# Transposed row loads by DMA in the expert stage of a decoder layer

**Trace summary.** How to read it: one execution, slowest core, us unless ns; L and a number is a source line. 1 busy time by engine, 2 the same in 40 slices (tenths; PEclk the granted TensorE clock), 3 DMA queues, 4 the chain that set the end, 5 groups by cost and what they waited for, 6 DMA issues and landing times.

```text
span 443.5 us, 9727 instructions
## 1 busy us (share of the span) xinstructions
PE 381.3 (86%) x2955; PEld 214.3 (48%) x2956; DVE 281.0 (63%) x783; ACT 245.4 (55%) x497; POOL 182.1 (41%) x308
## 2 busy tenths in 40 slices
PE   8988999997999899988999797899869999999500
PEld 3534344443344444442445444456537877778400
DVE  6388688879887878761576777667913343444172
ACT  1103477666566566565677767574405655656324
POOL 3634443655463423243011107177702444444443
PEclk9899999998899999996999999899988999999955
DMA  6572036331122212014562213011112222221162
GB/s 208 194 200 70 29 91 196 105 105 41 50 92 60 66 50 85 27 55 107 150 145 89 75 37 95 6 44 42 50 48 56 62 60 60 65 60 36 37 213 72
DMA packets 30751, 36.94 MB, mean 83 GB/s; under 512 B 4701, under 2 KB 24301, under 8 KB 30589
## 3 DMA queue, kind: packets, MB, share of 16 engines
q1 hardware_dynamic: 20856, 24.17, 18.5%
q10 hardware_dynamic: 7589, 7.65, 6.0%
q0 software_dynamic: 2272, 4.69, 3.2%
HBM read 24.55 MB, written 11.77 MB: 82 GB/s over the span
## 4 chain that ended last, share of the span: by engine, by line
PE 57%; DVE 14%; POOL 7%; issue 7%; DMA 7%; ACT 5%; SPq 1%; ACTq 0%; POOLq 0%; DVEq 0%
PE ov L644 7%; DVE neg_max L1391 7%; PE sc L586 7%; PE mT L858 6%; PE st L622 5%; PE sc L843 5%; PE st L843 4%; POOL x_sorted L1663 3%; PE ov L636 3%; ACT probs L963 3%; DMA Q<-q_rows 2%; PE sc L589 2%; PE st L615 2%; PE mT L541 2%; PE tb L678 2%
## 5 line engine op out<-in xcount | busy, mean ns | idle before, releaser
L1391 DVE TENSOR_REDUCE neg_max<-sc 128x1 f32<-128x384 f32 (+4 forms) x240 | 136.9, 595 | 60.5 <-PE sc L589 29.9
L963 ACT ACTIVATE probs<-st 128x512 f32<-128x512 f32 (+1 forms) x176 | 94.0, 559 | 60.4 <-PE st L622 57.8
L1626 POOL TENSOR_SCALAR_AFFINE_SELECT probs<-probs 128x512 f32<-128x512 f32 x64 | 41.3, 646 | 79.2 <-ACT probs L963 78.4
L586 PE MATMUL sc<-K,Q 72*128 72x128 bf16 (+3 forms) x256 | 65.8, 308 | 8.3 <-DVE neg_max L1391 7.1
L622 PE MATMUL st<-Q,K 75*128 75x512 bf16 (+3 forms) x256 | 65.3, 308 | 3.9 <-ACT probs L963 2.9
L1728 POOL DMA_INDIRECT y_pairs<-probs,t_at x39 | 37.4, 960 | 59.3 <-ACT probs L1125 58.7
L958 ACT ACTIVATE probs<-st 77x512 f32<-77x512 f32 x64 | 37.4, 594 | 27.0 <-PE st L617 26.7
L644 PE MATMUL ov<-probs,v_unit 128*32 128x128 f32 (+3 forms) x512 | 47.6, 464 | 1.0 <-POOL probs L1626 1.0
L586 PEld LDWEIGHTS sc<-K,Q 72*128 72x128 bf16 x256 | 20.7, 97 | 52.7 <-DVE neg_max L1391 43.6
L589 PE MATMUL sc<-causal,ident_bf 128*128 128x128 bf16 (+2 forms) x176 | 43.6, 248 | 0.0
L1500 DVE COPY t_at<-early 128x2 uint32<-128x2 uint32 x39 | 7.0, 179 | 55.3 <-PE tb L835 55.3
(11 more groups left out here) (247 smaller groups left out, 690.7 us busy)
## 6 DMA issues: line engine op xcount, KB each, us to landing
Q<-q_rows SPq DMA_DIRECT2D x32, 288.0 KB
early<-x_sorted SPq DMA_DIRECT2D x39, 65.0 KB, 1.8
probs<-y_pairs SPq DMA_DIRECT2D x8, 256.0 KB, 5.1
q_rows<-xparts SPq DMA_DIRECT2D x12, 128.0 KB, 2.8
early<-in_w_gate ACTq DMA_DIRECT2D x2, 748.0 KB, 5.6
early<-in_w_up ACTq DMA_DIRECT2D x2, 748.0 KB, 4.7
k_rows<-parts SPq DMA_DIRECT2D x3, 384.0 KB, 2.9
K<-k_rows SPq DMA_DIRECT2D x16, 72.0 KB
```

The source lines that it names most:

```text
L586: nc.tensor.matmul(bank[:, n * w:(n + 1) * w], Q[0:ROWS, u.k, g, i * P:(i + 1) * P], K[0:ROWS, u.k, 0:w], start=(n == 0), stop=False, skip ...
L963: nc.scalar.activation(probs[:, u.off % 2, a:a + w], bank[:, 0:w], ACT.Exp, scale=float(HD) ** -0.5).then_inc(p_ready, 1)
L1391: nc.vector.tensor_reduce(to, of, AX_X, ALU.max, negate=True).then_inc(s_used, 1)
L1626: pool.affine_select(out=diag, in_=diag, compare_op=ALU.is_ge, fill=0.0, base=0, pattern=[[0, G], [1, P]], channel_multiplier=-1).then_inc ...
```

**Old kernel.**

| | us |
|---|---|
| median of 3 runs | 446.19 (446.1 to 449.98) |
| the profiled execution | 445.27 |
| its span in the trace | 443.5 |
| first load of rows issued (SyncE, L513) | at 325.2 |
| first down product (TensorE, L858) | at 336.00 |
| last down product | at 413.27 |
| busy over the span: TensorE, VectorE, ScalarE, GpSimd | 381.3, 281.0, 245.4, 182.1 |

**Reference program.**

```python
x = layernorm(x + self_attention(x))
x = layernorm(x + cross_attention(x, ctx, mask))
logits = x @ gate_w
top_v, top_i = top_k(logits, 2)
top_p = softmax(top_v)
combine = zeros(T, 8).at[arange(T)[:, None], top_i].add(top_p)
g = einsum('th,ehi->tei', x, Wg)
u = einsum('th,ehi->tei', x, Wu)
d = einsum('tei,eih->teh', silu(g) * u, Wd)
shared = silu(x @ Sg) * (x @ Su) @ Sd
x = layernorm(x + einsum('te,teh->th', combine, d) + shared)
```

**Change tried.** Each tile's high and low half are loaded by a transposing DMA of their own, straight into the layout that the product needs, and number and weight by a third transfer of 8 bytes a row. The row transposes on TensorE and the copy to t_xT are gone, and the hidden product reads the row buffer. A buffer's next load therefore also waits for the hidden product that reads it. The buffers' pitch is 544 bytes instead of 520.

```diff
+ROW_PITCH = 2 * D + 16
...
-        rows = early[:, at:at + ROW_BUFS * half_row].bitcast(BF16).rearrange("p (a n) -> p a n", a=ROW_BUFS)
-        at += ROW_BUFS * half_row
-        t_xT = early[:, at:at + 2 * P].bitcast(BF16).rearrange("p (a n) -> p a n", a=2)
-        at += 2 * P
+        rows = early[:, at:at + ROW_BUFS * ROW_PITCH // 2].bitcast(BF16).rearrange("p (a n) -> p a n", a=ROW_BUFS)
+        at += ROW_BUFS * ROW_PITCH // 2
...
             def load_rows(x):
+                wait_apart(sp, t_gu_ready, x.t - ROW_BUFS + 1, passed)
                 wait_apart(sp, t_xT_out, x.t - ROW_BUFS + 1, passed)
                 at = sp.value_load(tile_row[0:1, bass.ds(x.a * GROUP_N + (x.m + 1), 1)], min_val=0, max_val=E * CAP + (E - 2) * P)
-                sp.dma_start(rows[:, x.n, :].bitcast(I32), x_sorted[bass.ds(at, P), :]).then_inc(row_in[x.n], 16)
+                for m in range(2):
+                    sp.dma_start(rows[:, x.n, m * P:(m + 1) * P], x_sorted[bass.ds(at, P), m * D // 2:(m + 1) * D // 2].bitcast(BF16),
+                                 transpose=True).then_inc(xT_in[x.n], 16)
+                sp.dma_start(rows[:, x.n, 2 * D:ROW].bitcast(I32), x_sorted[bass.ds(at, P), D:ROW // 2]).then_inc(row_in[x.n], 16)
...
-            def transpose_rows(x):
-
-                pe.wait_ge(row_in[x.n], x.turn())
-                wait(pe, t_xT_out, x.t)
-                to = xb[:, 0:P].bitcast(BF16)
-                for m in range(2):
-                    last = nc.tensor.transpose(to[:, m * P:(m + 1) * P], rows[:, x.n, m * D:(m + 1) * D], ident_bf[:, :])
-                last.then_inc(t_xT_ready, 1)
-
             def tile_hidden(x, e):
-                pe.wait_ge(t_xT_out, x.t + 1)
+                pe.wait_ge(xT_in[x.n], 2 * x.turn())
                 wait(pe, t_hid_s, x.t - 1)
                 for m, wt, ends in ((0, w_hi, 0), (0, w_lo, 0), (1, w_hi, 1)):
                     for w, bank in ((0, gb[x.half]), (1, ub[x.half])):
-                        last = nc.tensor.matmul(bank[:, 0:I], t_xT[:, x.half, m * P:(m + 1) * P],
+                        last = nc.tensor.matmul(bank[:, 0:I], rows[:, x.n, m * P:(m + 1) * P],
                                                 wt[:, w, bass.ds(e * I + IS, I)], start=(m == 0 and wt is w_hi), stop=(ends == 1))
...
-                if x.near(1).exists:
-                    transpose_rows(x.near(1))
...
-            transpose_rows(Tile(0, 0))
...
             def tile_in(x):
 
-                dve.wait_ge(t_xT_ready, x.t + 1)
-                wait(dve, t_gu_ready, x.t - 1)
+                dve.wait_ge(row_in[x.n], x.turn())
                 wait(dve, y_stored[x.n], x.turn(1))
-                nc.vector.tensor_copy(t_at[:, x.n, :], rows[:, x.n, 2 * D:ROW].bitcast(U32))
-                nc.vector.tensor_copy(t_xT[:, x.half, :], tb[:, 0:P].bitcast(BF16)).then_inc(t_xT_out, 1)
+                nc.vector.tensor_copy(t_at[:, x.n, :], rows[:, x.n, 2 * D:ROW].bitcast(U32)).then_inc(t_xT_out, 1)
```

More of the change, by code:

```diff
@@ L384, in decoder @@
         row_in = [sem(f"row_in{n}") for n in range(ROW_BUFS)]
+        xT_in = [sem(f"xT_in{n}") for n in range(ROW_BUFS)]
         t_xT_ready, t_xT_out, t_gu_ready, t_silu_s, t_hid_s, t_hT_ready, t_hT_out, t_y_ready, t_y_out = (
```

**Forecast.** SyncE's load issues were to bound the expert stage at 2.35 us a tile: 331.9 + 38 x 2.35 = 421 instead of 414 us for TensorE's end, 7 us later, so 453 us, between 440 and 480.

**After the run.**

| | before | after |
|---|---|---|
| median, us | 446.45 (4 runs) | 525.07 (4 runs) |
| the profiled execution, us | 445.27 | 526.17 |
| its span, us | 443.5 | 524.4 |
| first load of rows issued, at us | 325.2 | 329.7 |
| down product of tile 36 ends on TensorE, at us | 413.95 | 494.07 |

What follows compares the result with a forecast made beforehand.

Steps and rivals of the forecast that it cites:

- Slower, and through SyncE's issues overtaking TensorE's pace: Expert stage: three issues and one more wait a tile make SyncE set the pace; slower by over 1%, chance 0.55.
- the slot, estimated at 2.35 us a tile: SyncE's time per tile in the expert stage, with three load issues; break-even was put at 2.16 us.
- 1.12 us read for one plain load: Interval between SyncE's seven loads issued from 325.2 to 331.9 us, 0.34 us of it the issue itself.
- 0.6 us for each of two added issues: Estimated SyncE time per added issue, with address registers and a transposing issue dearer than a plain one.
- The form of the sum: End of TensorE's work in the expert stage: 331.9 + 38 x 2.35 = 421 us, 38 intervals after the first load.
- the 2.6 us: Time for the last tile's load to issue and land, within the sum for TensorE's end.
- the 4.1 us: Time the last tile takes after its load lands, taken from the kernel before, within the sum.
- 2.03 us a tile: TensorE's pace in the expert stage before the change, read from tile 0 (336.00) to tile 38 (413.27).
- The sum of 421 us: Forecast end of TensorE's work with SyncE setting the pace, instead of 414: 7 us later.
- three plain issues in 1.8 us: SyncE's time per tile at the plain issue's price, 1.12 + 2 x 0.34 us, just under TensorE's pace.
- The other side, 441 us: Transposing transfers issue and land like plain ones, TensorE keeps the pace at about 1.92 us; faster by over 1%: 0.25.
- The gain on TensorE: Row transposes removed from TensorE in the expert stage: 0.11 us a tile, 4.3 us over 39 tiles.

**Why the prediction was wrong.**

The main cause: SyncE issues the loads in order, and a transposing load holds it for 1.13 us where a plain one holds it for 0.34 us. With two of them, a third transfer and the read of the table, SyncE needs 4.12 us a tile, where TensorE needed 2.15 us, and 38 such intervals are nearly the whole stage. With the half loads made plain and nothing else changed, the kernel took 455.29 us instead of 525.07, and the slot was 2.48 us: 38 x 1.64 = 62 of the 70 us. Another 5.9 us are a stage that began earlier.

- Slower, and through SyncE's issues overtaking TensorE's pace: this held. In the chain of waits SyncE's instructions follow one another with no wait for a buffer, and a second read of the table, which moves no data through a queue, added 20 us.
- The step that failed is the slot, estimated at 2.35 us a tile: 1.12 us read for one plain load with all that goes with it, and 0.6 us for each of two added issues (which adds up to 2.32). It was 4.12. The two transposing issues take 1.27 and 1.32 us with their address registers, so 1.4 us of the miss is their price. The third issue, 0.44 us behind two transposing ones instead of a plain load's 0.34, is 0.1 us. The other 0.3 us is the loop: the 1.12 us was read from the first seven loads, which stand ahead of it, and the changed kernel's slot ahead of the loop was only 3.75 us; inside it, with the waits, their counting and the branch, the slot was 4.07.
- The form of the sum held, in part by luck. It counted 38 slots from the first issue, 2.6 us for the last tile to issue and land, and 4.1 us for it on TensorE. With the measured first issue and slot that is 329.7 + 38 x 4.12 + 2.6 + 4.1 = 493, and TensorE ended at 494.07. But the 2.6 us, of which the rows gave only 1.8 for the landing, measured 3.85, from the last tile's first issue at 486.35 to its hidden product at 490.20. And the 4.1 us, measured as 3.88, fits only because TensorE, which had waited 0.73 us for this tile's load and 1.64 us for the one before, ran that stretch at a granted clock of 0.50, its lower level of 1.2 GHz: the same matmuls and transposes took 2.07 us before, at 1.00.
- TensorE's pace was misread as 2.03 us a tile: the down product taken as that of the last of 39 tiles is that of the third from the end, so the 77.27 us from 336.00 to 413.27 are 36 intervals of 2.15 us. The sum of 421 us doesn't use the pace, and three plain issues in 1.8 us would have been under it all the same.
- Even the price taken as the least, three plain issues in 1.8 us, was too low. With plain half loads one issue follows the other after 0.53 us, 0.34 of it the issue and the rest its registers, and the loop's slot was 2.44 us, over TensorE's 2.15. So a transposing load as cheap as a plain one would still have lost: 455.29 us, 1.020 times the kernel before. The other side, 441 us, was not open with three transfers a tile from one engine.
- The range ended at 480 us because it took nearly 1 us as the upper bound of an issue, with no transposing load in the trace to read it from. The base was also taken as known, which left no room for both to be short.
- The gain on TensorE was sized about right and didn't matter: 0.11 us a tile were forecast; with the half loads left out after the sixth tile, a turn of the loop took 12.16 us instead of 12.94, 0.13 us a tile. The change bought that for two issues that cost SyncE about ten times as much each, 1.27 us.
- The Trainium skill's page Advanced Engine Details and Errata, section X-Bar Transpose (TRN2), says that transposing transfers are as fast as regular ones. The trace agrees for the data, which landed 1.2 us after the issue's end, against 1.4 us (1.7 - 0.34) for the same halves loaded plain. It doesn't hold for the issue, 1.13 against 0.34 us, and here the issue set the time.

One thing stays open. The stage began 4.5 us later than before, and two other runs that kept all the transposing loads also issued the first one late, at about 331 us, where the runs without most of them began at 322 to 324. Most of the delay is there by 35 us, in a stage whose code was not changed and where ScalarE waits 8.2 us instead of 6.6 for an early transfer (Q from q_rows). No run here was made to explain it.

**What to carry to other kernels.**

Price a load by the engine that issues it as well as by its bytes: count the instructions of one turn of the issuing engine (reads of registers, waits, every issue), and compare the sum with the pace of the engine that it feeds. Buffers don't help an issuer that is slower on the mean; they only hide how long one load takes to land. Before work is moved off a busy engine, look at how little time it really holds there: 0.11 us of TensorE for two transposes was the cheapest part of the tile there.

**What the runs showed of the hardware.**

- A transposing DMA issue of 128 x 128 elements of bf16 held SyncE 1.13 us (median of 78), and one of 64 x 128 held it 1.13 us too. The first, issued after a long idle time of the queue, took 1.22 us, which speaks against a queue that fills up.
- A plain issue of 128 rows from an address in a register took 0.34 us, and with its registers the next one started 0.53 us later.
- A third transfer of 8 bytes a row (1 KB in all) took 0.44 us to issue right behind two transposing ones, and 0.33 us behind two plain ones.
- A read of one table entry into SyncE's register cost 0.53 us a tile with its moves and checks, as long as a plain load's whole turn.
